# Latent attention restaged on tiles of 4 heads by 32 queries, with block-diagonal queries made on GpSimd

## The chip, the cores and the metric

The kernel runs on one core of one Trainium2 chip. The time is device microseconds of one launch; the figure before is the median of three timed runs. A further execution was taken by the hardware profiler, and all rows below come from that one.

## What is computed

A stack of two layers on x of 32 sequences x 256 tokens x 128 channels, with a layer norm after every part: a Newton-iterated attention, a top-1 expert layer, grouped-query attention, and a last part made of latent attention and a top-2 expert layer. The change is in the latent attention, per sequence (S = 256, 16 heads of 8 channels, latent 64):

```python
def _mla(h, Wq, Wdkv, Wuk, Wuv, Wo):
    q = (h @ Wq).reshape(B, S, HEADS, hd)
    c = h @ Wdkv
    k = (c @ Wuk).reshape(B, S, HEADS, hd)
    v = (c @ Wuv).reshape(B, S, HEADS, hd)
    scores = jnp.einsum('bqhd,bkhd->bhqk', q, k) / jnp.sqrt(hd)
    scores = jnp.where(causal, scores, -1e9)
    a = jax.nn.softmax(scores, axis=-1)
    return jnp.einsum('bhqk,bkhd->bqhd', a, v).reshape(B, S, D) @ Wo
x = x + _mla(_rmsnorm(x, g1), Wq, Wdkv, Wuk, Wuv, Wo)
```

## The kernel before, in words

The stages run one after the other, each in a block of its own in which every engine has its own instruction stream, ordered by hand and tied by semaphores. X (64 tiles of 128 rows) stays on chip. Stage 1 takes 0 to 2290 us of the trace, routing and the first expert layer to 2746, the grouped-query stage from 2749 to 3715, the latent stage from 3719 to 4738, routing and the second expert layer the rest.

**The grouped-query stage** (`quad_stage`, L1603, with `gqa`, L2007) handles 32 sequences. A sequence has five steps, `QUAD_ROWS` (L1579): a step holds one or two blocks of 32 queries, (7), (0,6), (1,5), (2,4), (3), and for each block only the keys that the causal mask leaves, (b+1)*32. A score tile has 4 heads x 32 queries on its partitions, and four such units stand side by side in two PSUM banks: 512 columns a bank in the middle steps. There are two slots of scores, and step j uses slot (5u + j) mod 2 for the sequence's parity u. TensorE's order in step j (L1867) is: weigh the values of step j-2 (L2061), score step j (L1844) and add the mask (L1853), turn the widened reciprocals of step j-2 (the "take", L1792), transpose the probabilities of step j-1 (L1864), then the other jobs of the step. Each job is a small piece of the next sequence's projections or of the last one's output; all jobs share two work banks and are counted by `job_made` and `job_read`. VectorE's order (L1987) is: reciprocals of the sums of step j-1 (L1985), peaks of step j (L1977), in step 0 the rows of the next sequence (L1935), then the reading half of the same jobs. ScalarE (L1909) copies the transposed probabilities of step j-1 (L1907), then makes the exponentials of step j with their sums (L1898: one activation for each unit and block, and one read of the accumulator for each). GpSimd keeps the rows (L1760) and widens the reciprocals (L2065), which the take turns, so that VectorE can copy them (L2071) and multiply them into the heads (L2078). A job whose third field is True waits until every earlier job has been read (`waits_for_last`).

**The latent stage** (`softmax_stage`, L1199, with `latent`, L2116) also handles 32 sequences, in six steps (`ATT_CHUNKS`, L1195) over three slots. A step has 128 queries on its partitions and 1024 columns of heads by keys: 8 heads x 128 keys for the first half of the queries, 4 heads x 256 keys for the second, so the only keys left out are those of the second half for the first half of the queries. The score of a step (L2186) is two matmuls of 128 x 512 against `kM`, a block-diagonal copy of the keys in which head h has its 8 rows only. SyncE fills `kM` with 16 transfers a sequence (L2180), after the keys were read out of the work bank. `weigh` (L2198) makes for each head and key block two products, one with the values and one with `head_ones`, so that the sums come out of TensorE; one reciprocal (L2204) and one multiplication (L2206) a sequence finish the heads. TensorE's order in a step (L1434) is transpose (L1430), weigh, score, mask (L1420), jobs. The jobs are the transpose of the rows (L2146, step 0), the queries and the latent (L2151 and L2152, step 1), keys and values (L2159 and L2161, step 2) and the output projection (L2210, step 4). At the start GpSimd clears `kM` and `vM` (L1334), and VectorE waits for that before its first rows (L1499, L1503).

Of the kernel before, what the change touches and what calls it, by code (L numbers as in the profile page):

```python
# [28 lines left out]
P = 128  # L29
B, N, D = 32, 256, 128  # L30
TILES = B * N // P
H = 16
# [1162 lines left out]
ATT_CHUNKS = [(0, 0, 8), (1, 0, 4), (1, 4, 4), (0, 8, 8), (1, 8, 4), (1, 12, 4)]  # L1195
ATT_STEPS = len(ATT_CHUNKS)


def softmax_stage(nc, ctx, sems, name, X, kept, centre, scale, second_scale, stats, c, kind):  # L1199

    def sb(n, shape, dt=F32):
        return ctx.enter_context(nc.sbuf_tensor(f"{name}_{n}", shape, dt))

    def ps(n, shape):
        return ctx.enter_context(nc.psum_tensor(f"{name}_{n}", shape, F32))

    rows = [sb(f"rows{u}", [P, 2, D]) for u in range(2)]
    lean_rows = [sb(f"lean_rows{u}", [P, 2, D]) for u in range(2)] if second_scale is not None else None
    TAKES = kind.takes

    TURN_FIRST = kind.slots > 2
    SLOTS, WORK, HEADS = kind.slots, kind.work_banks, kind.heads_banks
    scores = [ps(f"scores{s}", [P, 1024]) for s in range(SLOTS)]  # L1220
    heads = [ps(f"heads{s}", [P, 512]) for s in range(HEADS)]
    work = [ps(f"work{s}", [P, 512]) for s in range(WORK)]
    att = [sb(f"att{s}", [P, 1024]) for s in range(SLOTS)]
    attT = [sb(f"attT{s}", [P, 1024]) for s in range(SLOTS)]
    peak = [sb(f"peak{s}", [P, 8]) for s in range(SLOTS)]
    if TAKES:
        total = [sb(f"total{s}", [P, 8]) for s in range(SLOTS)]
        rinv = [sb(f"rinv{s}", [P, 8]) for s in range(SLOTS)]
        rwide = [sb(f"rwide{s}", [P, 512]) for s in range(SLOTS)]
    total_rows = sb("total_rows", [P, 2, D])  # L1230
    lnst = sb("lnst", [P, 2, 6])
    agg = sb("agg", [P, 2, 2])

    weights_loaded = sems(name + "_weights_loaded")
    rows_ready = sems(name + "_rows_ready")
    rows_kept = sems(name + "_rows_kept")
    job_made = sems(name + "_job_made")
    job_read = sems(name + "_job_read")
    scored = [sems(f"{name}_scored{s}") for s in range(SLOTS)]
    peak_ready = [sems(f"{name}_peak_ready{s}") for s in range(SLOTS)]  # L1240
    att_ready = [sems(f"{name}_att_ready{s}") for s in range(SLOTS)]
    if TAKES:
        rinv_ready = [sems(f"{name}_rinv_ready{s}") for s in range(SLOTS)]
        rwide_ready = [sems(f"{name}_rwide_ready{s}") for s in range(SLOTS)]
    turned = [sems(f"{name}_turned{s}") for s in range(SLOTS)]
    attT_ready = [sems(f"{name}_attT_ready{s}") for s in range(SLOTS)]
    heads_read = [sems(f"{name}_heads_read{s}") for s in range(HEADS)]
    if not TAKES:
        heads_made = sems(name + "_heads_made")
    ln_step = sems(name + "_ln_step")  # L1250

    k = kind(sb, sems, c, rows if second_scale is None else lean_rows)
    project_jobs, finish_jobs = k["project"], k["finish"]
    NP, NF = len(project_jobs), len(finish_jobs)
    PROJECT_STEPS, FINISH_STEPS = k["project_steps"], k["finish_steps"]
    PER_SLOT = ATT_STEPS // SLOTS
    PER_BANK = ATT_STEPS // HEADS if TAKES else 1

    ORDER = []
    for step in range(ATT_STEPS):  # L1260
        if TAKES:
            ORDER += [(step, 0 if step >= SLOTS else -1, "take")]
        ORDER += [(step, 1, a) for a, at in enumerate(PROJECT_STEPS) if at == step]
        ORDER += [(step, -1, a) for a, at in enumerate(FINISH_STEPS) if at == step]

    def body_jobs(first=False, last=False):
        return [job for job in ORDER if not (first and job[1] < 0 or last and job[1] > 0)]

    MISSING = len(ORDER) - len(body_jobs(first=True))

    def jobs_before(n):

        return NP if isinstance(n, int) and n == 0 else n * len(ORDER) + NP - MISSING

    def bank_before(u, first):
        return NP if first else u * len(ORDER) + NP - MISSING

    def projected(n):  # L1280

        if isinstance(n, int) and n == 0:
            return NP
        order = body_jobs(first=isinstance(n, int) and n == 1)
        return jobs_before(n - 1) + max(i for i, (_, to, _) in enumerate(order) if to == 1) + 1

    def run_step(n, u, step, first, last, run, kinds=("take", "other")):

        for i, (at, to, a) in enumerate(body_jobs(first, last)):
            if at == step and ("take" if a == "take" else "other") in kinds:  # L1290
                run(n + to if to else n, u if to == 0 else 1 - u, jobs_before(n) + i,
                    (bank_before(u, first) + i) % WORK, to == 1, a, step)

    def run_tail(run):
        index = jobs_before(B - 1) + len(body_jobs(last=True))
        left = ([("take", step) for step in range(SLOTS)] if TAKES else []) + [(a, ATT_STEPS) for a in range(NF)]
        for i, (a, step) in enumerate(left):
            run(B - 1, (B - 1) % 2, index + i, (bank_before(1, False) + len(body_jobs(last=True)) + i) % WORK,
                False, a, step)

    def bodies(eng, body):

        body(0, 0, 0, first=True)
        body(1, 1, 0)
        with eng.Fori(1, B // 2 - 1) as i:
            body(i * 2, 0, i)
            body(i * 2 + 1, 1, i)
        body(B - 2, 0, B // 2 - 1)
        body(B - 1, 1, B // 2 - 1, last=True)

    def behind(n, u, j, lag):

        return (n, u, j - lag) if j >= lag else (n - 1, 1 - u, j - lag + ATT_STEPS)

    def exists(j, lag, first):
        return j >= lag or not first

    def used(n, j):

        return n * PER_SLOT + j // SLOTS  # L1320

    with nc.Block() as block:

        @block.sync
        def _(sp):
            for dst, src in k["loads"]:
                sp.dma_start(dst, src).then_inc(weights_loaded, 16)
            if k["spread"]:
                k["spread"](sp, job_read, projected, bodies)

        @block.gpsimd
        def _(pool):
            for zeros in k["zeros"]:
                pool.memset(zeros, 0.0).then_inc(k["zeroed"], 1)  # L1334

            def keep(n, u):
                pool.wait_ge(rows_ready, n + 1)
                pool.tensor_copy(kept[:, bass.ds(n * 2, 2), :], rows[u][:, :, :]).then_inc(rows_kept, 1)

            def widen(n, u, j):  # L1340

                s = j % SLOTS
                half, h0, nh = ATT_CHUNKS[j]
                pool.wait_ge(rinv_ready[s], used(n, j) + 1)
                if not (isinstance(n, int) and n == 0 and j < SLOTS):

                    pool.wait_ge(att_ready[s], used(n, j) + 1)
                out = rwide[s][:, 0:nh * k["head_dim"]].rearrange("p (h d) -> p h d", h=nh)
                pool.tensor_tensor(out, broadcast_last(rinv[s][:, 0:nh], k["head_dim"]),
                                   broadcast_middle(c["ones"][:, 0:k["head_dim"]], nh), ALU.mult)\  # L1350
                    .then_inc(rwide_ready[s], 1)

            def body(n, u, i, first=False, last=False):
                if first:
                    keep(0, 0)
                if not last:
                    keep(n + 1, 1 - u)
                if TAKES:
                    for j in range(ATT_STEPS):
                        widen(n, u, j)  # L1360

            bodies(pool, body)

        @block.tensor
        def _(pe):
            pe.wait_ge(weights_loaded, 16 * len(k["loads"]))
            pe.wait_ge(c["const_step"], CONSTANTS)

            def job(n, u, index, b, is_p, a, step):
                if a == "take":  # L1370

                    j = (step - SLOTS) % ATT_STEPS
                    s = j % SLOTS
                    pe.wait_ge(job_read, index + 1 - WORK)
                    pe.wait_ge(rwide_ready[s], used(n, j) + 1)
# [9 lines left out]
                elif not (isinstance(index, int) and index < WORK):  # L1385
                    pe.wait_ge(job_read, index + 1 - WORK)
# [1189 lines left out]
```

## Time and profile before

| | us |
|---|---|
| median of 3 runs | 5306.59 |
| lowest and highest run | 5293.24, 5334.29 |
| profiled execution | 5287.05 |
| its span | 5285.5 |
| TensorE busy | 4246.7 (80%) |
| VectorE busy | 3097.2 (59%) |
| ScalarE busy | 2936.3 (56%) |
| GpSimd busy | 355.5 (7%) |

Times within the trace count from the span's start. Busy time is the union of an engine's instructions. An instruction's duration includes its way through the engine, so a row of pipelined matmuls is best read from the start of one group to the start of the next. The profile names engines PE (TensorE), PEld (its weight loads), DVE (VectorE), ACT (ScalarE), POOL (GpSimd), SP (SyncE, which issues the transfers).

### The profile page before, as it was taken

The page shows a single profiled execution, that of the slowest core. Times are in us where ns is not written, and L with a number is a line of the kernel's source. Part 1 is how long each engine was busy: PE and PEld are TensorE (multiplying, and loading weights), DVE is VectorE, ACT ScalarE, POOL GpSimd, SP SyncE. Part 2 cuts the span into 40 slices and gives each one's busy share as a digit, 9 for nine tenths or more (in the row PEclk, how much of TensorE's full clock was granted, in tenths as well). Part 3 has the DMA queues.
Part 4 walks back from the last instruction along what each step waited for, and adds up shares of the span by engine and source line. Part 5 has one row for each costly group of instructions (what it writes and reads, how often), then busy time and mean ns, then how long its engine had stood idle before and what let it go on. Part 6 is the DMA issues. An engine that isn't in the chain of part 4 may idle for free. (4 is left out here: it accounts for less than half of the span.)

```text
span 5285.5 us, 97828 instructions
## 1 busy us (share of the span) xinstructions
PE 4246.7 (80%) x34164; PEld 3163.3 (60%) x34164; DVE 3097.2 (59%) x10467; ACT 2936.3 (56%) x6423; POOL 355.5 (7%) x457
## 2 busy tenths in 40 slices
PE   6878777777777788753809999999699999988998
PEld 4555555555555555553708787888455555566775
DVE  5777777787787777840036666665344444444444
ACT  5776677777777776721305555555355555553222
POOL 0000000000000000014151111111000000000000
PEclk9888899999999988956959999999899999997999
DMA  0000000000000000101210000000000000000001
GB/s 14 10 10 9 9 8 7 9 9 9 9 9 9 9 9 6 47 6 62 75 45 13 15 12 15 12 15 13 6 5 4 4 5 4 4 4 16 0 0 32
DMA packets 131991, 74.27 MB, mean 14 GB/s; under 512 B 55520, under 2 KB 125920, under 8 KB 131808
## 3 DMA queue, kind: packets, MB, share of 16 engines
q1 hardware_dynamic: 125792, 58.70, 4.3%
q0 software_dynamic: 6016, 13.64, 0.9%
q8 instruction: 53, 0.87, 0.1%
q14 instruction: 130, 1.06, 0.1%
HBM read 25.93 MB, written 18.87 MB: 8 GB/s over the span
## 5 line engine op out<-in xcount | busy, mean ns | idle before, releaser
L568 ACT ACTIVATE s_root<-s_dist,ones 128x1024 f32<-128x1024 f32 x720 | 797.5, 1113 | 544.5 <-PE s_dist L490 541.1
L639 DVE BATCH_NORM_STATS2 s_st<-s_w 128x6 f32<-128x512 f32 (+7 forms) x2048 | 791.6, 446 | 333.0 <-ACT s_w L575 330.2
L490 PE MATMUL s_dist<-s_step_hi,ident_h 128*128 128x512 f16 (+7 forms) x2048 | 380.7, 306 | 491.6 <-DVE s_step_hi L655 491.2
L575 ACT ACTIVATE s_w<-s_root 128x512 f32<-128x512 f32 x1152 | 661.8, 621 | 18.3
L1467 ACT ACTIVATE mla_att<-mla_scores,mla_peak 128x128 f32<-128x128 f32 (+1 forms) x1024 | 340.4, 429 | 476.3 <-DVE mla_peak L1539 476.3
L490 PEld LDWEIGHTS s_dist<-s_step_hi,ident_h 128*128 128x128 f16 x2048 | 159.5, 104 | 631.7 <-DVE s_step_hi L655 591.6
L1539 DVE TENSOR_REDUCE mla_peak<-mla_scores 128x4 f32<-128x1024 f32 (+1 forms) x192 | 234.8, 1223 | 492.2 <-PE mla_scores L1420 492.2
L2186 PE MATMUL mla_scores<-mla_kM,mla_qT 128*128 128x512 f32 x768 | 384.2, 623 | 13.1 <-DMA mla_kM<-mla_kT 13.1
L1898 ACT ACTIVATE gqa_att<-gqa_scores,gqa_peak 128x256 f32<-128x256 f32 (+7 forms) x1024 | 375.3, 405 | 21.7 <-DVE gqa_peak L1977 21.7
L1907 ACT ACTIVATE gqa_attT<-gqa_scores 128x512 f32<-128x512 f32 (+1 forms) x320 | 160.2, 552 | 399.7 <-PE gqa_scores L1864 399.7
L490 PE MATMUL s_dist<-s_step_lo,ident_h 128*128 128x512 f16 (+7 forms) x2048 | 375.7, 303 | 0.0
L490 PE MATMUL s_dist<-s_lam,ident 128*128 128x512 f32 (+7 forms) x1024 | 314.0, 449 | 42.5 <-DVE s_lam L627 42.3
L2396 ACT ACTIVATE s_hid<-s_hid_ps 128x1024 f32<-128x1024 f32 x128 | 131.1, 1024 | 325.8 <-PE s_hid_ps L2360 325.8
L2413 DVE SCALAR_TENSOR_TENSOR s_acc<-s_out_ps,s_part,s_acc 128x128 f32<-128x128 f32 x512 | 144.1, 343 | 269.3 <-PE s_out_ps L2372 267.3
L451 PE MATMUL s_heads<-s_vX,s_wT 128*128 128x33 f32 (+1 forms) x2304 | 290.6, 281 | 1.8 <-ACT s_wT L582 0.7
L451 PEld LDWEIGHTS s_heads<-s_vX,s_wT 128*128 128x128 f32 x2304 | 280.3, 198 | 19.4 <-DVE s_om L681 11.1
L2372 PEld LDWEIGHTS s_out_ps<-s_w,s_hid 128*128 128x128 f32 x2048 | 248.6, 192 | 60.7 <-issue 60.7
L490 PEld LDWEIGHTS s_dist<-s_lam,ident 128*128 128x128 f32 x1024 | 183.9, 203 | 150.1 <-DVE s_lam L627 71.0
L1977 DVE TENSOR_REDUCE gqa_peak<-gqa_scores 128x4 f32<-128x1024 f32 (+7 forms) x256 | 183.7, 749 | 142.8 <-PE gqa_scores L1853 142.8
L2360 PE MATMUL s_hid_ps<-hT_all,s_w 128*128 (+1 forms) x512 | 243.1, 598 | 22.9 <-DMA s_w<-in_L_ffn_w 22.9
L2372 PE MATMUL s_out_ps<-s_w,s_hid 128*128 128x128 f32 x2048 | 249.1, 275 | 0.0
L490 PEld LDWEIGHTS s_dist<-s_step_lo,ident_h 128*128 128x128 f16 x2048 | 181.1, 103 | 99.6 <-issue 13.3
(245 smaller groups left out, 7896.8 us busy)
## 6 DMA issues: line engine op xcount, KB each, us to landing
s_qM<-s_qT SPq DMA_DIRECT2D x512, 8.0 KB
mla_kM<-mla_kT SPq DMA_DIRECT2D x512, 8.0 KB
gqa_vX<-gqa_vX SPq DMA_DIRECT2D x64, 96.0 KB, 2.1
slots<-s_slot_zeros SPq DMA_DIRECT2D x8, 640.0 KB, 6.1
s_rows<-slots SPq DMA_DIRECT2D x40, 128.0 KB, 2.1
done<-s_res POOLq DMA_DIRECT2D x40, 128.0 KB, 2.2
s_xin<-in_L_attn_x SPq DMA_DIRECT2D x32, 128.0 KB, 2.2
s_xres<-in_L_attn_x SPq DMA_DIRECT2D x32, 128.0 KB, 2.1
```

What stands on the lines that cost most here:

```text
L451: last = pe.matmul(heads[:, to * VW:(to + wide) * VW], block, values, start=begins, stop=True, skip_group_check=True)
L490: last = pe.matmul(interleaved(dist[s], mu)[:, at:at + keys, :], identity[:, :], broadcast_middle(values[:, unit:unit + 2], keys), start=F ...
L568: act.activation(root[s][:, :], dist[s][:, :], ACT.Abs_reciprocal_sqrt, bias=c["ones"][:, 0:1])\
L575: act.activation(w[s][:, part], root[s][:, part], ACT.Square).then_inc(w_ready[s], 1)
L639: last = dve.bn_stats(st[s][:, unit:unit + 2, :].rearrange("p h c -> p (h c)"), w[s][:, at:at + 2 * keys_of(b)])
L1467: last = act.activation(att[s][:, a * keys:(a + 1) * keys], scores[s][:, a * keys:(a + 1) * keys], ACT.Exp, bias=peak[s][:, a:a + 1], accu ...
L1539: dve.tensor_reduce(peak[s][:, 0:nh], scores[s][:, :].rearrange("p (h k) -> p h k", h=nh), AX.X, ALU.max, negate=True).then_inc(peak_ready ...
L1898: last = act.activation(att[s][:, at:at + keys], scores[s][:, at:at + keys], ACT.Exp, bias=peak[s][:, unit:unit + 1], accum_out=total[s][: ...
L1977: last = dve.tensor_reduce(k["by_unit"](peak[s], r), source, AX.X, ALU.max, negate=True)
L2186: pe.matmul(out[:, b * 512:(b + 1) * 512], qT[u][:, half * P:(half + 1) * P], kM[u][:, h0 + b * per:h0 + (b + 1) * per, 0:keys], start=Tru ...
L2360: last = pe.matmul(hid_ps[v][:, b, :], w1[:, e, b * P:(b + 1) * P], hT_all[:, bass.ds(i * SPAN, SPAN)], start=True, stop=True)
L2372: last = pe.matmul(out_ps[v][:, t, :], hid[v][:, b, t * P:(t + 1) * P], w2[:, e, b, :], start=(b == 0), stop=(b == FB - 1), skip_group_che ...
```

## The change

`softmax_stage` goes, and the latent stage is run by `quad_stage`. Its scores then have the grouped-query form: four units of 4 heads x 32 queries, five steps, two slots, 64 rows of contraction for each half of the array (heads 0 to 7 and 8 to 15). In place of block-diagonal keys there are block-diagonal queries `qM`: eight GpSimd multiplications a sequence, each of 128 x 256 elements, multiply the queries by a column of a 0/1 mask, `head_mask`. The 16 transfers of keys go. The six transfers of the stage that lay shifted values side by side in `vX` now run for the latent stage too. Sums come from the accumulator reads, the reciprocals are widened on GpSimd against a 0/1 pattern `own`, turned on TensorE and copied by VectorE; VectorE then multiplies and adds up over four head positions. Probabilities and values are weighed with 32 columns of weights for each of the four units. The output projection moves from step 4 to step 3. GpSimd makes the parts of the next sequence after it widened steps 2, 3 and 4 (three, three and two parts); it first waits, ahead of widening step 2, until the queries were read. Score of step 0 waits for all eight. The stage's semaphores are now its own, cleared at its end with a barrier.

```diff
-ATT_CHUNKS = [(0, 0, 8), (1, 0, 4), (1, 4, 4), (0, 8, 8), (1, 8, 4), (1, 12, 4)]
-ATT_STEPS = len(ATT_CHUNKS)
-def softmax_stage(nc, ctx, sems, name, X, kept, centre, scale, second_scale, stats, c, kind):
...
+    head_of = sb("head_of", [P, H])
+    head_mask = c["head_mask"] = sb("head_mask", [P, H // 2])
...
+            def part_queries(u, parts):
+
+                for x in parts:
+                    k["part_queries"](pool, u, x).then_inc(queries_ready[u], 1)
+
             def body(n, u, i, first=False, last=False):
                 if first:
                     keep(0, 0)
+                    if k["query_parts"]:
+                        pool.wait_ge(job_read, queries_projected(0))
+                        part_queries(0, range(k["query_parts"]))
                 if not last:
                     keep(n + 1, 1 - u)
                 for j in range(STEPS):
+                    if k["query_parts"] and not last and j == min(k["query_steps"]):
+                        pool.wait_ge(job_read, queries_projected(n + 1))
                     widen(n, u, i, j)
+                    if k["query_parts"] and not last and j in k["query_steps"]:
+                        part_queries(1 - u, k["query_steps"][j])
...
                 if j == 0:
                     pe.wait_ge(job_read, projected(n))
-                    if k["spread"]:
-                        pe.wait_ge(k["spread_done"][u], (i + 1) * k["spread_count"])
+                    if k["query_parts"]:
+                        pe.wait_ge(queries_ready[u], (i + 1) * k["query_parts"])
...
+            dve.tensor_reduce(head_of[:, :], c["ident"][:, :].rearrange("p (h d) -> p h d", d=DH), AX.X, ALU.add)\
+                .then_inc(patterns_made, 1)
+            dve.wait_ge(patterns_made, 2)
+            dve.tensor_tensor(head_mask[:, :], head_of[:, 0:H // 2], head_of[:, H // 2:H], ALU.add)
...
-        kM = [sb(f"kM{u}", [P, H, N]) for u in range(2)]
-
-        vM = [sb(f"vM{u}", [P, 2, 4, 4 * (4 * DH + DH)]) for u in range(2)]
+
+        qM = [sb(f"qM{u}", [P, 2, BLOCKS, 4, QB]) for u in range(2)]
+        vX = [sb(f"vX{u}", [P, 8, 4, 4 * DH]) for u in range(2)]
...
-                for h in range(H):
-                    rows_of = slice(h * DH, (h + 1) * DH)
-                    sp.dma_start(kM[u][rows_of, order(h), :], kT[u][rows_of, :]).then_inc(spread_done[u], 16)
...
+        def part_queries(pool, u, x):
+
+            return pool.tensor_scalar(qM[u][:, x // 4, :, x % 4, :],
+                                      qT[u][:, :].rearrange("p (b q) -> p b q", q=QB),
+                                      c["head_mask"][:, x:x + 1], None, ALU.mult)
+
+        def weigh(pe, out, r, mu, q, values, turned, first):
+            m = 2 * mu + q
+            return pe.matmul(out[m * QB:(m + 1) * QB, r * P:(r + 1) * P], values[:, m, :], turned, start=first, stop=True,
+                             tile_position=(0, m * QB), skip_group_check=True)
...
+        def take_heads(dve, n, u, s, j, heads):
+            rows_of = QUAD_ROWS[j]
+            columns = len(rows_of) * P
+            dve.tensor_tensor(scaled[:, 0:columns], heads[:, 0:columns], rsumsT[s][:, 0:columns], ALU.mult)\
+                .then_inc(scaled_ready, 1)
+            dve.wait_ge(scaled_ready, n * STEPS + j + 1)
+            to = blocks_of(oT[u][:, :].rearrange("p (a b q) -> p a b q", a=1, q=QB), rows_of).squeeze(1)
+            return dve.tensor_reduce(to, scaled[:, 0:columns].rearrange("p (r g q) -> p r q g", g=4, q=QB), AX.X, ALU.add)
...
+            "query_parts": 8, "query_job": 1, "query_steps": {2: range(0, 3), 3: range(3, 6), 4: range(6, 8)},
...
-            "finish_steps": [4],
+            "finish_steps": [3],
...
-        with ExitStack() as inner:
-            softmax_stage(nc, inner, sems, "mla", X, rows3, stats, rstd, both, stats, c, latent(dram["mla"]))
+        with own_semaphores(nc) as own, ExitStack() as inner:
+            quad_stage(nc, inner, own, "mla", X, rows3, stats, rstd, both, stats, c, latent(dram["mla"]))
```

## Rows read from the trace of the kernel before

**Rows 1.** Windows (stage 1, grouped-query, latent): length, busy PE PEld DVE ACT POOL, clock.

```profile
25.00:2275.00 2250.00, 1713.80 (x11795) 1252.38 (x11796) 1736.71 (x7039) 1618.61 (x2312) 0.00 (x0) 0.93 0.04 11
...
2900.00:3600.00 700.00, 663.16 (x6675) 564.17 (x6675) 430.83 (x954) 396.26 (x1765) 113.15 (x143) 1.00 0.05 13
3900.00:4600.00 700.00, 646.18 (x6662) 410.11 (x6661) 315.19 (x597) 377.07 (x1002) 9.27 (x23) 0.99 0.02 4
```

**Rows 2.** The waits, latent stage, 3900:4600: us in total, times, longest.

```profile
POOL rows L1338 <- DVE mla_lean_rows L1503: 697.6, 23, 31.4
...
PE mla_work L2146 <- DVE mla_lean_rows L1503: 53.8, 23, 2.3
```

**Rows 3.** The tile mla_kM: waits that its transfers ended, us, times.

```profile
  DMA mla_kM<-mla_kT: 13.1, 1
```

**Rows 4.** Timeline, grouped-query stage, one sequence: start, us, engine, line.

```profile
3002.08 0.18 DVE L1985 RECIPROCAL gqa_rinv<-gqa_total 128x4 f32<-128x4 f32 x1 [0.40 <-ACT gqa_att L1898]
...
3002.24 1.14 PE L1844 MATMUL gqa_scores<-gqa_kT,gqa_qT 64*128 64x256 f32 x8
...
3002.34 0.61 POOL L2065 TENSOR_TENSOR gqa_rwide<-gqa_rinv,ones 128x256 f32<-128x256 f32 x1 [2.01 <-DVE gqa_rinv L1985]
...
3004.72 0.59 DVE L1935 TENSOR_SCALAR gqa_rows<-X,stats,rstd 128x128 f32 x2
...
3005.74 0.66 PE L2061 MATMUL gqa_heads<-gqa_attT,gqa_vX 128*64 128x128 f32 x8
...
3006.32 1.39 PE L1844 MATMUL gqa_scores<-gqa_kT,gqa_qT 64*128 64x224 f32 x16
...
3009.64 1.99 PE L2036 MATMUL gqa_work<-gqa_xT,gqa_wq 128*128 128x256 f32 x8 [0.61 <-DVE gqa_rsumsT L2071]
...
3027.14 0.72 PE L1844 MATMUL gqa_scores<-gqa_kT,gqa_qT 64*128 64x128 f32 x8
...
3028.40 0.20 DVE L1985 RECIPROCAL gqa_rinv<-gqa_total 128x8 f32<-128x8 f32 x1 [1.59 <-ACT gqa_att L1898]
...
3031.48 0.18 DVE L1985 RECIPROCAL gqa_rinv<-gqa_total 128x4 f32<-128x4 f32 x1 [0.38 <-ACT gqa_att L1898]
```

**Rows 5.** The timeline, latent stage, one sequence.

```profile
4000.26 0.34 DVE L1499 TENSOR_SCALAR mla_rows<-X,stats,rstd 128x128 f32 x1
...
4001.03 0.34 DVE L1503 TENSOR_SCALAR mla_lean_rows<-X,stats,both 128x128 f32 x1
...
4007.22 0.60 PE L2151 MATMUL mla_work<-mla_hT,mla_wq 128*128 128x256 f32 x2
...
4007.75 0.65 PE L2152 MATMUL mla_work<-mla_hT,mla_wdown 128*64 128x256 f32 x2
...
4012.53 0.70 PE L2159 MATMUL mla_work<-mla_cT,mla_wuk 64*128 64x256 f32 x2
...
4013.07 0.60 PE L2161 MATMUL mla_work<-mla_wuv,mla_cT 64*128 64x128 f32 x4
...
4018.89 0.45 PE L2198 MATMUL mla_heads<-mla_attT,mla_vM 128*32 128x128 f32 x8
...
4019.57 0.44 PE L2198 MATMUL mla_heads<-mla_attT,head_ones 128*32 128x128 f32 x8
...
4021.97 0.61 PE L2210 MATMUL mla_work<-mla_wo,mla_oT 128*128 128x128 f32 x4
```

**Rows 6.** Groups by line and form, grouped-query stage, 2900:3600, GpSimd.

```profile
L2065 POOL TENSOR_TENSOR gqa_rwide<-gqa_rinv,ones 128x256 f32<-128x256 f32 x48 | 29.5, 614 | 77.9 <-DVE gqa_rinv L1985 77.9
...
L1760 POOL COPY X<-gqa_rows 128x256 f32 x24 | 9.6, 398 | 60.9 <-DVE gqa_rows L1935 60.9
```

**Rows 7.** The timeline, start of the latent stage.

```profile
3728.79 0.35 DVE L1499 TENSOR_SCALAR mla_rows<-X,stats,rstd 128x128 f32<-128x128 f32 x1 [9.58 <-POOL mla_vM L1334]
...
3737.41 10.82 SPq L2180 DMA_DIRECT2D mla_kM<-mla_kT  x16
3749.51 0.50 PEld L2186 LDWEIGHTS mla_scores<-mla_kM,mla_qT 128*128 128x128 f32 x2 [13.34 <-issue]
```

More of the change, by code:

```diff
@@ L1650, in quad_stage @@
     v_spread = [sems(f"{name}_v_spread{u}") for u in range(2)]
+    queries_ready = [sems(f"{name}_queries_ready{u}") for u in range(2)]
     ln_step = sems(name + "_ln_step")
@@ L1684, in projected, with queries_projected @@
         return jobs_before(n - 1) + max(i for i, (_, to, _) in enumerate(order) if to == 1) + 1
+    def queries_projected(n):
+        if isinstance(n, int) and n == 0:
+            return k["query_job"] + 1
+        order = body_jobs(first=isinstance(n, int) and n == 1)
+        return jobs_before(n - 1) + order.index((PROJECT_STEPS[k["query_job"]], 1, k["query_job"])) + 1
     def run_step(n, u, i, step, first, last, run, kinds=("take", "other")):
@@ L2118, in latent @@
     LATENT = 64
-    def order(h):
-        return h % 4 * 4 + h // 4
     def kind(sb, sems, c, rows):
@@ L2165, in take_kv @@
         def take_kv(dve, w, u):
[L2166 to L2169 removed]
+            dve.tensor_copy(vX[u][:, 0:2, :, :].rearrange("p t m d -> p t (m d)"),
+                            w[:, N:2 * N].rearrange("p (t n) -> p t n", t=2))
             return dve.tensor_copy(kT[u][:, :], w[:, 0:N])
[L2172 to L2181 removed]
@@ L2183, in score @@
-        def score(pe, u, half, h0, nh, keys, out):
-            per = 512 // keys
-            for b in range(2):
-                pe.matmul(out[:, b * 512:(b + 1) * 512], qT[u][:, half * P:(half + 1) * P],
-                          kM[u][:, h0 + b * per:h0 + (b + 1) * per, 0:keys], start=True, stop=False,
-                          skip_group_check=True)
-        def weigh(pe, u, j, half, h0, nh, attT, out):
-            for kb in range(half + 1):
-                for a in range(nh):
-                    m, g = divmod(h0 + a, 4)
-                    col = (a * (half + 1) + kb) * P
-                    for which, values in enumerate((vM[u][:, kb, g, 32 * m:32 * m + 32], c["head_ones"][:, m, :])):
-                        at = which * N + half * P
-                        last = pe.matmul(out[32 * g:32 * g + 32, at:at + P], values, attT[:, col:col + P],
-                                         start=(j == 0 and a < 4 and which == 0), stop=False,
-                                         tile_position=(0, 32 * g), skip_group_check=True)
-            return last
```

374 lines of the change are left out of this document (27 added, 347 removed).

## The prediction

> **What bounds the kernel now.** I read the windows first, to see which engine fills the latent stage, then the waits in it, then the timeline of one sequence, and last the same in the grouped-query stage, since the change moves the latent stage onto that stage's program. In 700 us of the latent stage TensorE is busy 646.2, ScalarE 377.1 and VectorE 315.2 [rows 1]: TensorE bounds it. GpSimd keeps rows once a sequence: 23 waits of 697.6 us in all [rows 2] and its own 9.3 us of work [rows 1] make 706.9 / 23 = 30.7 us a sequence. TensorE has one wait worth the name in that time, 53.8 / 23 = 2.3 us for the next sequence's rows [rows 2]. The 16 transfers of keys, though they take SyncE 10.8 us to issue [rows 7], held TensorE up once in the whole stage, for 13.1 us [rows 3], at its start. So taking the transfers away is worth something once; what can change the 30.7 is the new order of the work.
>
> **The change part by part.** All sums are made against the profiled execution, 5287.05 us; the median of the three runs shown is 19.5 above it.
>
> *Work that goes.* With keys cut block by block a sequence has 4 x 1152 = 4608 score columns where it had 6 x 1024 = 6144, so 36 transposes for 48, and a quarter less to exponentiate. Weighing has 12 products of half, block and values, in 4 units, two passes each: 96 instructions where there were 192, since the sums come from ScalarE's accumulators now. 32 of them, as the latent stage issues them, take from 4018.89 to 4019.57 + 0.44, that is 1.12 us [rows 5], so 8, 16 and 24 take 0.28, 0.56 and 0.84.
>
> *Work that comes, and its cover.* The accumulator reads: the grouped-query stage has the same 32 exponentials with reads and the same copies, and its ScalarE is busy 396.3 of 700 us [rows 1] in sequences of 29.4 us (3002.08 to 3031.48 [rows 4]), 16.6 us each; that lies beside TensorE as long as a sequence takes more. VectorE gets copy, multiplication and addition for five tiles and loses a reciprocal and a multiplication; in the grouped-query stage it is busy 430.8 of 700 [rows 1], so I cost it at nothing but for the one copy that TensorE waits for, which is in the steps below. Without that cover each of its ten multiplications and additions would cost some tenths of a us (0.34 is one of VectorE's operations on 128 columns [rows 5]). The six transfers of values are issued in step 2 and needed two steps into the next sequence; they run in the grouped-query stage without a row of waits.
>
> *The chain that is left.* TensorE would no longer be full, so I go from one step's score to the next. In the grouped-query stage score(1) begins at 3006.32 and the job behind its transposes at 3009.64, held by VectorE's copy of the take [rows 4]: a head of 3.32 us, in which mask, peaks and copy lie. Every latent job but the first waits for the last reading in the same way, so steps 1 to 3 get this head, then the job, then weighing:
> - Step 0: in the grouped-query stage score(0) to score(1) is 6.32 - 2.24 = 4.08 [rows 4], set by peaks, the next sequence's rows, their transpose and weigh. The latent stage makes two kinds of rows, 4000.26 to 4001.03 + 0.34 = 1.11 us [rows 5] for 0.59 [rows 4], so + 0.52; weighing 8 is 0.28 for 0.66, so - 0.38. 4.2.
> - Step 1: 3.32 + queries and latent, 4007.22 to 4007.75 + 0.65 = 1.18 [rows 5], + 0.56 = 5.1.
> - Step 2: 3.32 + keys and values, 4012.53 to 4013.07 + 0.60 = 1.14 [rows 5], + 0.84 = 5.3.
> - Step 3: 3.32 + output projection, 0.61 [rows 5], + 0.84 = 4.8.
> - Step 4: from score(4) at 3027.14 to the reciprocal of its sums at 3031.48 is 4.34 [rows 4]. There the new wait begins.
>
> *The new wait.* Score(0) of the next sequence waits for eight parts of queries, and GpSimd makes the last two after it widened step 4, so after the exponentials of step 4 and their reciprocal. In the grouped-query stage score(0) starts 0.16 us after the start of that reciprocal (3002.08 to 3002.24) and widening 0.26 after it [rows 4]. Now: 0.26, widening of 128 columns, two parts, and 0.1 to hand over. Widening of 256 columns takes 0.614 [rows 6]; for half I take 0.40, an estimate. No row shows GpSimd multiplying by a column. A copy of the same 128 x 256 takes 0.398 and a product of two tensors 0.614 [rows 6]; it cannot be below nothing, and I take 0.5, between, as it has one tensor and a column as inputs. So 0.26 + 0.40 + 1.0 + 0.1 = 1.76, and step 4 is 4.34 + 1.76 = 6.1; with 0.398 or 0.614 a part it is 5.9 or 6.3. Behind the wait in TensorE's queue stand the take and the transposes of step 4; ScalarE's copy of step 4 waits for those, and VectorE's peaks of step 0 for the score. GpSimd's other wait, ahead of widening step 2, is for a reading that VectorE does a step earlier, so I cost it at nothing; were it late, the take of step 2 would be late by as much.
>
> The Trainium skill, "GPSIMD Engine Reference", section "Engine selection", says that elementwise products belong on VectorE, that GpSimd is about half as fast with two inputs and near line rate with one. By that a part is the copy's 0.398 rather than my 0.5, and a sequence 0.2 us shorter, some 6 us in all.
>
> *Sum.* 4.2 + 5.1 + 5.3 + 4.8 + 6.1 = 25.5 us. TensorE's clock: it was granted 1.00 and 0.99 where it was busy 95% and 92%, and 0.93 in stage 1, where it is busy 1713.8 of 2250, 76% [rows 1]. On this chain stand scores (1.14, 1.39 and 0.72 [rows 4], and about 1.25 for each of the two between), jobs (2.9) and weighing (2.5), about 11 us. At 0.93 they take 0.8 longer. 26.3 us a sequence, 4.4 less than 30.7, and 32 x 4.4 = 141.
>
> *Start and end.* VectorE waited 9.58 us for `kM` and `vM` to be cleared, and from the first transfer to the first score were 3749.51 - 3737.41 = 12.1 us [rows 7]. `vX` has 1024 columns where `kM` and `vM` have 5376 and weights have to land anyway, so 1 to 3 us of the first; eight parts of 0.5 take 4 us, part of it beside keys and values, so 8 to 10 of the second; a barrier at the end costs about 1 (an estimate; 0 to 2). Together 11 less, 8 to 13. In all 152: 5135 for the profiled execution, 5155 for the median.
>
> **The rivals.**
> 1. *The last parts hide.* If widening and parts were done by the time TensorE comes to score(0), step 4 is 4.34 + 0.16 = 4.5 and a sequence 24.7: 32 x 6.0 + 11 = 203 less, 5104. Against it stands GpSimd's order; for it, that TensorE could be late itself, as it is at 3002.24.
> 2. *The clock falls further.* With waits in steps 0 and 4 TensorE could be granted 0.75, between stage 1's 0.93 and the lower of its two levels, 0.5 of full. The 11 us then take 3.7 longer: 29.2 a sequence, 32 x 1.5 + 11 = 59 less, 5248. The 2.3 us wait before [rows 2] left 0.99 [rows 1], which speaks against it. The Trainium skill, "TensorE: Matmul & The Clock Gate", section "HAM oscillation", says that idle stretches between bursts are paid again, as the burst behind them runs at the lower clock; a 0.75 is what this would look like.
> 3. *GpSimd becomes the bound, and the kernel slower.* GpSimd widens step 3 once its sums' reciprocal begins, 3028.40 - 3027.14 = 1.26 us into step 4 [rows 4]; behind that stand three parts, widening step 4 and two more. Step 4 is then 1.26 + 0.26 + 0.614 + 0.40 + 0.1 = 2.63 + 5 x a part, once a part is over 0.8, and a sequence 26.3 - 6.1 + 2.63 = 22.8 + 5 x a part. It decides at 1.6 us a part, where the 4.4 a sequence and the 11 of the start are gone; at 2 us it is 32.8, so 32 x 2.1 - 11 = 56 more, 5363. For it: the operation is in no row. Against: 0.398 and 0.614 [rows 6] for the same size.
> 4. *The change doesn't free TensorE.* 64-row scores, five takes and twice as many score instructions could cost what transposes and weighing give back; then 30.7 stays, and only the 11 are won: 5296. Against: the heads of 3.32 are read from that very program [rows 4].
>
> **How the numbers follow.** Forecast 0.63, rivals 0.12, 0.13, 0.06, 0.06. A measurement of this kernel tells about 1% (53 us, 5254) from no change. The forecast, rival 1 and eight of rival 2's thirteen lie below: 0.83 faster. Rival 4 and the other five: 0.11 the same. Rival 3: 0.06 slower. The range runs from 5085 (rival 1 with 0.6 of the clock's 0.8 back, 32 x 0.6 = 19 below 5104) to 5255, which takes in rival 2; left out are rivals 3 and 4 and the ends of 1 and 2. The likeliest case alone is 5113 to 5203, 25.0 to 27.8 us a sequence.
>
> **What would show it.** Right: a latent stage some 150 us shorter, sequences of 26.3; score(0) waiting about 1.6 us longer for GpSimd than the grouped-query stage's; step 4 the longest; parts of 0.4 to 0.6; TensorE busy some 70 to 75%; a clock of 0.9 to 0.97 there; first score within 20 us of the stage's start. Wrong: parts over 1 us; a clock under 0.85; VectorE named as releaser of TensorE in steps 1 to 3 for more than the copy; stages other than this one longer.

## The result, and the profile after

| | before | after |
|---|---|---|
| median of the runs, us | 5307.36 (5293.24 to 5334.29, 4 runs) | 5225.27 (5211.12 to 5256.93, 4 runs) |
| profiled execution, us | 5287.05 | 5225.71 |
| its span, us | 5285.5 | 5224.1 |

The ratio of the runs is 0.987, 95% interval 0.983 to 0.991: the kernel is faster, clear of the noise, but by less than 2%. The medians of the table are 82 us apart (1.5%) where 152 were forecast. The time is inside the range (5085 to 5255) and above the likeliest case's own (5113 to 5203).

The stages first. From the first transfer of its weights to the router's first rows the latent stage took 4740.46 - 3719.47 = 1021.0 us before and 4677.39 - 3746.48 = 930.9 after: 90 less. The grouped-query stage, from its first score to its last, took 929.5 and 929.3. Its first score begins at 2769.20 and 2796.51, so ahead of it, where the code is the same, the profiled execution after lost 27 us; that is why the two spans differ by only 61. In the ten traces of this document that start lies between 2738 and 2808, with no order by edit. So the latent stage is read by itself.

Windows of the kernel after, stage 1 and the latent stage (columns as in [rows 1]):

```profile
25.00:2275.00 2250.00, 1747.97 (x11695) 1273.77 (x11696) 1722.11 (x6961) 1599.51 (x2287) 0.00 (x0) 0.91 0.04 11
...
3900.00:4600.00 700.00, 528.31 (x5698) 401.88 (x5689) 414.17 (x1116) 414.36 (x1827) 254.59 (x349) 0.87 0.03 7
```

TensorE is busy 528 of 700 us where it was 646 [rows 1]: it no longer fills the stage, as forecast. Its granted clock is 0.87 where it was 0.99; the forecast had 0.93. VectorE is busy 414 us, ScalarE 414 and GpSimd 255, so none of them fills it either, and what is left is a chain: each engine waits in turn for another's result.

The start, from the timeline of the kernel after:

```profile
3746.48 0.35 SPq L1362 DMA_DIRECT2D mla_wq<-in_L_ffn_Wq  x1
...
3758.08 7.24 POOL L1805 TENSOR_SCALAR mla_qM<-mla_qT,mla_head_mask 128x256 f32<-128x256 f32 x8 [3.99 <-DVE mla_cT L1789]
...
3765.46 2.08 PE L1480 MATMUL mla_scores<-mla_kT,mla_qM 64*128 64x256 f32 x8 [5.36 <-POOL mla_qM L1805]
```

From the first transfer to the first score are 19.0 us; before, 3749.51 [rows 7] - 3719.47 = 30.0. The forecast's 11 us came, though the eight parts took 7.24 us and not 4. Of them 3.4 lie ahead of VectorE's first rows (9.3 us after the first transfer before, 5.9 after; forecast 1 to 3) and 7.7 behind them (forecast 8 to 10): two small misses that cancel.

One sequence of the kernel after, step 4 and what surrounds it, from the timeline:

```profile
4001.09 2.08 PE L1480 MATMUL mla_scores<-mla_kT,mla_qM 64*128 64x256 f32 x8 [3.26 <-POOL mla_qM L1805]
...
4003.66 0.83 PE L1500 MATMUL mla_scores<-ident,mla_att 128*128 128x128 f32 x4
...
4020.98 0.71 PE L1480 MATMUL mla_scores<-mla_kT,mla_qM 64*128 64x128 f32 x8
...
4022.44 0.20 DVE L1624 RECIPROCAL mla_rinv<-mla_total 128x8 f32<-128x8 f32 x1 [0.18 <-ACT mla_att L1534]
...
4022.73 0.62 POOL L1815 TENSOR_TENSOR mla_rwide<-mla_rinv,mla_own 128x256 f32<-128x256 f32 x1 [1.69 <-DVE mla_rinv L1624]
...
4023.32 2.72 POOL L1805 TENSOR_SCALAR mla_qM<-mla_qT,mla_head_mask 128x256 f32<-128x256 f32 x3
...
4025.18 0.18 DVE L1624 RECIPROCAL mla_rinv<-mla_total 128x4 f32<-128x4 f32 x1 [0.51 <-ACT mla_att L1534]
...
4026.01 0.40 POOL L1815 TENSOR_TENSOR mla_rwide<-mla_rinv,mla_own 128x128 f32<-128x128 f32 x1
4026.39 1.82 POOL L1805 TENSOR_SCALAR mla_qM<-mla_qT,mla_head_mask 128x256 f32<-128x256 f32 x2
...
4028.35 2.08 PE L1480 MATMUL mla_scores<-mla_kT,mla_qM 64*128 64x256 f32 x8 [3.68 <-POOL mla_qM L1805]
```

Two things are to be seen. Widening of step 4 has its sums at 4025.36 and starts only at 4026.01: the three parts of step 3 keep GpSimd until then, so GpSimd works without a pause from 4022.73 to 4028.21, and TensorE waits 3.68 us. And the score behind the wait takes 2.08 us for the 1.14 that the same eight instructions take in the grouped-query stage [rows 4]: half clock, for most of it. How far this reaches differs. In 16 of 31 sequences step 1 takes 6.2 to 7.2 us, and its score is at half clock too, as in the row below (2.56 for 1.39); in the other 15, as in the sequence above, step 1 takes 4.97. Seven or eight of a kind follow on each other.

```profile
3800.17 2.56 PE L1480 MATMUL mla_scores<-mla_kT,mla_qM 64*128 64x224 f32 x16
```

The tile of the queries, kernel after (shortest, median and longest in ns; then who waited for it, us and times):

```profile
L1805 POOL TENSOR_SCALAR mla_qM<-mla_qT,mla_head_mask x256: 913/923/933, 3758.1 to 4644.7; 128x256 f32<-128x256 f32 x128
...
  PE mla_scores L1480: 115.0, 32
```

A part is 0.923 us. The forecast took 0.5 and had 0.398 and 0.614 as its ends.

The table sets the steps, from the start of one step's score to the next's, beside the forecast; means over 31 sequences, from the starts of the score rows in the timelines. Clock is that of 600 us of the stage (3900 to 4500, in the last row 3750 to 4350, as that kernel's latent stage ends near 4400).

| us | step 0 | 1 | 2 | 3 | 4 | sequence | clock |
|---|---|---|---|---|---|---|---|
| forecast | 4.2 | 5.1 | 5.3 | 4.8 | 6.1 | 25.5, with the clock 26.3 | 0.93 |
| after | 5.58 | 5.87 | 5.02 | 4.58 | 7.35 | 28.40 | 0.86 |
| early steps | 4.68 | 5.05 | 4.98 | 4.58 | 4.73 | 24.02 | 0.98 |
| product with the mask | 5.13 | 6.13 | 5.02 | 4.58 | 6.13 | 26.99 | 0.86 |
| fill before the wait | 4.38 | 5.78 | 5.09 | 4.58 | 7.30 | 27.12 | 0.95 |
| transfers, no parts | 4.40 | 5.66 | 5.28 | 4.58 | 3.78 | 23.70 | 0.94 |
| constant, no mask | 5.60 | 6.30 | 5.03 | 4.58 | 6.93 | 28.44 | |
| early and product | 4.40 | 5.61 | 5.25 | 4.58 | 3.74 | 23.58 | 0.95 |
| rows first | 4.63 | 5.66 | 4.99 | 4.58 | 7.38 | 27.24 | 0.87 |
| early, product, rows first | 2.87 | 5.61 | 4.99 | 4.58 | 3.73 | 21.78 | 1.00 |

After against forecast: step 0 + 1.4, step 1 + 0.8, step 2 - 0.3, step 3 - 0.2, step 4 + 1.25, less the 0.8 that the forecast held for the clock: 2.1 us a sequence. That is 32 x 2.1 = 67 us, beside the 62 that the stage is short of the forecast in these traces (152 - 90) and the 70 of the medians (152 - 82).

### The profile page after: what moved, and what is told of

Read it like the earlier page. It is cut to its first block and busy times, and to the rows that moved or that the text cites. A ratio compares the mean times of both kernels' runs of the same rounds, so it can differ in the third digit from the quotient of the medians.

```text
span 5224.1 us, 96726 instructions
## 1 busy us (share of the span) xinstructions
PE 4074.1 (78%) x32180; PEld 3142.1 (60%) x32180; DVE 3194.2 (61%) x11088; ACT 2942.3 (56%) x7383; POOL 658.0 (13%) x871
## 5 line engine op out<-in xcount | busy, mean ns | idle before, releaser
L490 PE MATMUL s_dist<-s_step_hi,ident_h 128*128 128x512 f16 (+7 forms) x2048 | 395.8, 315 | 470.5 <-DVE s_step_hi L655 470.3
L1534 ACT ACTIVATE mla_att<-mla_scores,mla_peak 128x256 f32<-128x256 f32 (+7 forms) x1024 | 373.7, 401 | 21.5 <-DVE mla_peak L1616 21.3
L1543 ACT ACTIVATE mla_attT<-mla_scores 128x512 f32<-128x512 f32 (+1 forms) x320 | 166.7, 553 | 362.0 <-PE mla_scores L1500 361.1
L490 PE MATMUL s_dist<-s_lam,ident 128*128 128x512 f32 (+7 forms) x1024 | 324.5, 461 | 40.6 <-DVE s_lam L627 40.2
L1480 PE MATMUL mla_scores<-mla_kT,mla_qM 64*128 64x256 f32 (+7 forms) x2048 | 233.4, 370 | 115.0 <-POOL mla_qM L1805 115.0
L1616 DVE TENSOR_REDUCE mla_peak<-mla_scores 128x4 f32<-128x1024 f32 (+7 forms) x256 | 183.4, 748 | 228.3 <-PE mla_scores L1489 228.2
L841 POOL COPY X<-route_rows 128x256 f32 (+1 forms) x32 | 12.9, 402 | 2353.6 <-DVE route_rows L816 2353.5
L1480 PEld LDWEIGHTS mla_scores<-mla_kT,mla_qM 64*128 64x128 f32 x2048 | 184.7, 220 | 157.8 <-issue 100.7
```

The source lines that it names most:

```text
L490: last = pe.matmul(interleaved(dist[s], mu)[:, at:at + keys, :], identity[:, :], broadcast_middle(values[:, unit:unit + 2], keys), start=F ...
L1480: pe.matmul(scores[s][:, to:to + keys], k["queries"](u, q, b)[dims, :], k["keys"](u, q)[dims, 0:keys], start=(x == 0 and q == 0), stop=Fal ...
L1534: last = act.activation(att[s][:, at:at + keys], scores[s][:, at:at + keys], ACT.Exp, bias=peak[s][:, unit:unit + 1], accum_out=total[s][: ...
L1543: act.activation(attT[s][:, part], scores[s][:, part], ACT.Copy).then_inc(attT_ready[s], 1)
L1616: last = dve.tensor_reduce(k["by_unit"](peak[s], r), source, AX.X, ALU.max, negate=True)
```

## The experiments

The theory to test (A): GpSimd's parts make TensorE wait, and the clock that the wait costs makes steps 0 and 1 long too. Against it stand B (step 0 is VectorE's chain, not the clock) and C (GpSimd remains a bound and an edit only moves its delay); later D (ScalarE bounds the sequence by now). Ratios are against runs of the kernel before on the same chip.

### Early steps

```
-            "query_parts": 8, "query_job": 1, "query_steps": {2: range(0, 3), 3: range(3, 6), 4: range(6, 8)},
+            "query_parts": 8, "query_job": 1, "query_steps": {2: range(0, 8)},
```

> All eight parts of queries are made right behind the widening of step 2; nothing else moves. Theory A (the wait and its echo): the excess over the forecast is GpSimd's two parts of 0.92 us behind the exponentials of step 4, and the lower clock in steps 0 and 1 is the echo of the idle time that this wait gives TensorE. Then the parts end 0.62 + 8 x 0.92 = 8.0 us after step 3's reciprocal of step 2, some 4.7 us into step 4: step 4 takes 4.6 to 4.9 us for 7.3, step 0 4.3 for 5.4 to 5.8, step 1 5.0 for 5.0 to 7.2, a sequence 23.6 to 24.2 for 28.4, the kernel 5075 to 5100 for 5225, the granted clock of the stage over 0.95 for 0.87. Theory B (step 0 is long because of VectorE's peaks and two kinds of rows, not because of the clock): step 4 falls as in A, step 0 stays at 5.4, a sequence 25 to 26, the kernel 5130 to 5150. Theory C (GpSimd is the bound: eight parts and five widenings in a row only move the delay to the widenings of steps 3 and 4, and their takes hold TensorE up): a sequence stays above 27 us, the kernel above 5185.

Measured: 5101.86 us, ratio 0.961 (0.953 to 0.969), 2 us above what A expected; 24.02 us a sequence. GpSimd and score(0) in the timeline of this kernel:

```profile
4010.98 7.23 POOL L1805 TENSOR_SCALAR mla_qM<-mla_qT,mla_head_mask 128x256 f32<-128x256 f32 x8
4018.18 0.98 POOL L1815 TENSOR_TENSOR mla_rwide<-mla_rinv,mla_own 128x256 f32<-128x256 f32 x2
...
4018.27 1.13 PE L1480 MATMUL mla_scores<-mla_kT,mla_qM 64*128 64x256 f32 x8 [0.78 <-POOL mla_qM L1805]
```

The parts have the same length and the same count; they stand only earlier. The wait falls from 3.68 to 0.78, score(0) runs at full clock (1.13), and steps 0 and 1, which the edit doesn't touch, fall by 0.9 and 0.8. That is A's pattern. Of C something is left: score(0) still starts when the last part ends, and two widenings wait for it.

### Product with the mask in place of the column

```
-            return pool.tensor_scalar(qM[...], qT[...], c["head_mask"][:, x:x + 1], None, ALU.mult)
+            return pool.tensor_tensor(qM[...], qT[...],
+                                      c["head_mask"][:, x:x + 1].unsqueeze(2).to_broadcast([P, BLOCKS, QB]),
+                                      ALU.mult)
```

> The parts stay where the change put them, but each is a product of two tensors, the mask column broadcast over the elements, in place of a multiplication by a column. Theory A: the operation's form costs the 0.92 us; the widening of 256 columns, a product of two tensors, takes 0.61, so a part does too, step 4 takes 6.1 to 6.3 us for 7.3, a sequence 25.8 to 27.2 for 28.4, as the clock still falls in the wait of about 2.4 us or not; the kernel 5140 to 5185. Rival (the scattered 32-element pieces of the output cost it, or VectorE's use of the memory): a part stays near 0.9 and the kernel at 5225.

Measured: 5146.19 us, ratio 0.974 (0.967 to 0.982). The part in this kernel:

```profile
L1805 POOL TENSOR_TENSOR mla_qM<-mla_qT,mla_head_mask x256: 612/614/617, 3701.3 to 4542.1; 128x256 f32<-128x256 f32 x128
```

A part is 0.614, to the ns GpSimd's product of this size [rows 6], and step 4 is 6.13. The forecast's own sum with this price, 4.34 + 0.26 + 0.40 + 2 x 0.614 + 0.1, is 6.33. So the formula of step 4 was sound at that price, its 0.40 for widening 128 columns included (4026.01 in the kernel after), and what failed was the price in it. Steps 0 and 1 stay long (5.13, 6.13): with the wait that is left, 74.8 us in 32 times or 2.3 each, the granted clock is 0.86 as before the edit.

### Constant in place of the column

```
-                                      c["head_mask"][:, x:x + 1], None, ALU.mult)
+                                      1.0, None, ALU.mult)
```

> The changed kernel with each part multiplied by the constant 1 and not by a column of the mask: same operation, same 128 x 256 elements in and out, same layout; the mask is left out, so the queries are not block-diagonal. If the column operand is what a part pays for, a part falls from 0.92 to about the 0.40 of GpSimd's copy of this size, step 4 to about 5.7 and the kernel to 5110 to 5150. If it is the operation itself (or the layout written, which the product of two tensors wrote in 0.61), a part stays at 0.85 to 0.95 and the kernel within 1% of 5225.

Measured: 5241.73 us in one run, within 1% of 5225. The part in this kernel:

```profile
L1805 POOL TENSOR_SCALAR mla_qM<-mla_qT x256: 837/848/861, 3767.6 to 4654.9; 128x256 f32<-128x256 f32 x128
```

The column is worth 0.075 of the 0.923 us; the operation itself costs 0.848, more than the product of two tensors that writes the same layout. At 0.848 rival 3's formula gives 2.63 + 5 x 0.848 = 6.87 for step 4, and it is 6.93. Why this operation costs more than the product of two tensors no run here shows. The sequence is no shorter for it (28.44): step 1 took 0.43 more, in this one run.

### Fill before the wait

```
                     if k["query_parts"]:
+                        for x in range(24):
+                            pe.transpose(scores[s][:, x % 8 * P:(x % 8 + 1) * P], c["ident"][:, :], c["ident"][:, :])
                         pe.wait_ge(queries_ready[u], (i + 1) * k["query_parts"])
```

> As the change, but TensorE makes 24 transposes of the identity, about 2.6 us, into the free score banks before it waits for the queries; nothing reads them. Theory A: the wait stays (step 4 7.3 us), but the clock no longer falls in it: step 0 4.3 us for 5.4 to 5.8, step 1 5.0 for up to 7.2, a sequence 26.2 for 28.4, the kernel 5150 to 5165, granted clock of the stage 0.95 or more. Theory B (step 0 is VectorE's chain, the clock costs next to nothing): steps 0 and 1 as they were, a sequence 28 to 28.5, the kernel 5215 to 5235.

Measured: 5174.05 us, ratio 0.976 (0.969 to 0.983), 9 us above what A expected. Added work made the kernel faster than the changed one: the two ratios' intervals just meet, at 0.983, and in the traces a sequence takes 27.12 for 28.40. Step 1 of one sequence, and the fill and the score behind it in the next, in this kernel's timeline:

```profile
4000.83 1.91 PE L1502 MATMUL mla_scores<-ident,mla_att 128*128 128x128 f32 x8
...
4018.33 2.84 PE L1475 MATMUL mla_scores<-ident 128*128 128x128 f32 x24
4022.00 1.14 PE L1482 MATMUL mla_scores<-mla_kT,mla_qM 64*128 64x256 f32 x8 [0.82 <-POOL mla_qM L1807]
```

Step 4 is as long as before the edit (7.30), score(0) starts on the same release, and takes 1.14 instead of 2.08; step 0 falls from 5.58 to 4.38. Nothing but TensorE's pace differs, so B is out for the excess of step 0: its 1.2 us were the clock. Step 1 fell by only 0.1, against the expectation: in 20 of 31 sequences the half clock now stands there alone, as in the first row, where the transposes of step 1 take 1.91 us for 1.04.

### Transfers in place of the parts

Sixteen transfers a sequence, issued by SyncE as the kernel before issued those of the keys, write the blocks; both query tiles are cleared once at the start.

```
+                    sp.wait_ge(job_read, queries_projected(n))
+                    for h in range(H):
+                        k["move_queries"](sp, u, h).then_inc(queries_ready[u], 16)
...
-            "query_parts": 8, "query_job": 1, "query_steps": {2: range(0, 3), 3: range(3, 6), 4: range(6, 8)},
+            "query_parts": 0, "query_dmas": H, "query_job": 1, "move_queries": move_queries,
```

> The new tiles with the block-diagonal queries made by 16 transfers a sequence, issued by SyncE once the queries are read, in place of GpSimd's eight parts; the query tiles are cleared once at the start. Theory A: the transfers are issued in about 10.6 us and land by some 3 us into step 4, so score(0) waits for nothing but the values of step 3: step 4 4.0 to 4.6 us, step 0 4.3, steps 1 to 3 as in the change, a sequence 22.8 to 23.8, and the start some 8 us longer; the kernel 5070 to 5095. Rival (22 transfers a sequence in one queue, 14 us of issue, are late for the score or for the values): TensorE waits for transfers, a sequence 26 us or more, the kernel 5160 or more.

Measured: 5094.7 us, ratio 0.963 (0.957 to 0.969). With GpSimd out of the chain step 4 is 3.78, 3.6 us less and below the 4.0 to 4.6 expected, so the whole of its length over that was GpSimd's. The rival fell: transfers held the score up once for long, by 11.1 us at the start. What remains is in step 0 and 1 of this kernel's timeline:

```profile
4006.89 0.44 PE L1784 MATMUL mla_work<-ident,mla_lean_rows 128*128 128x128 f32 x2 [1.65 <-DVE mla_lean_rows L1582]
...
4007.61 1.79 PE L1484 MATMUL mla_scores<-mla_kT,mla_qM 64*128 64x224 f32 x16
...
4009.74 1.91 PE L1504 MATMUL mla_scores<-ident,mla_att 128*128 128x128 f32 x8
```

TensorE waits 1.65 us for the next sequence's rows, and behind that the score takes 1.79 (1.39 in [rows 4]) and the transposes 1.91 (1.04 one step on). This led to the runs with the rows moved.

### Early steps and product together

The first two edits in one kernel.

> The two edits that each helped, together: all eight parts behind step 2's widening, and each part a product with the broadcast mask (0.61 us). Theory A (GpSimd's wait and its echo in the clock are the whole difference): the parts end some 5 us after step 2's widening, before TensorE comes to score(0), so step 4 is 3.6 to 3.9 us, as where the transfers made the queries, and POOL's wait for mla_qM goes to under 5 us in the stage. Step 0 is 4.4, steps 2 and 3 are 5.0 and 4.6. Step 1 is 5.0 if the clock holds and 5.7 if it falls behind the wait for the rows in step 0, as it did with transfers. 22.7 to 23.6 us a sequence, kernel 5060 to 5095, not above the version with early steps alone. Rival C (GpSimd stays a bound): widening of step 3 comes late by the time of the parts, the take of step 3 is late with it, and the kernel is no faster than with early steps alone (5102).

Measured: 5069.16 us, ratio 0.957 (0.950 to 0.963). The eight parts end at 4014.48, with the widening of step 3 right behind them, and score(0) begins without a wait (timeline of this kernel):

```profile
4009.87 4.61 POOL L1805 TENSOR_TENSOR mla_qM<-mla_qT,mla_head_mask 128x256 f32<-128x256 f32 x8
...
4014.46 0.61 POOL L1816 TENSOR_TENSOR mla_rwide<-mla_rinv,mla_own 128x256 f32<-128x256 f32 x1
...
4016.34 1.13 PE L1480 MATMUL mla_scores<-mla_kT,mla_qM 64*128 64x256 f32 x8
```

A held but for step 2, which took 5.25 for 5.0: it is long in the sequences in which step 1 is. Step 1 is again on its slow side (5.61). C fell. The sequence equals that with transfers, 23.58 for 23.70: GpSimd's queries can cost nothing, by order and form alone.

That the wait for the rows is what slows step 1 is not shown. TensorE's waits for them from 3900 to 4500 (us in total, times, longest), with early steps alone and here:

```profile
PE mla_work L1780 <- DVE mla_lean_rows L1578: 35.6, 25, 1.7
...
PE mla_work L1780 <- DVE mla_lean_rows L1578: 41.3, 25, 1.7
```

With early steps alone they are nearly as long, a wait for the parts stands beside them, and step 1 is still 5.05.

### Rows first

```
+                    if j == 0 and not last:
+                        if not first:
+                            dve.wait_ge(rows_kept, n)
+                        normalise_rows(n + 1, 1 - u)
                     peaks(n, u, i, j)
-                    if j == 0 and not last:
-                        if not first:
-                            dve.wait_ge(rows_kept, n)
-                        normalise_rows(n + 1, 1 - u)
                     run_step(n, u, i, j, first, last, job)
```

> The changed kernel with the rows alone moved ahead of step 0's peaks; the parts stay as they are. While TensorE waits 3.7 us for the parts VectorE stands idle for 5.3 us, so the rows cost nothing there. Theory A: step 4 stays 7.3, step 0 falls from 5.6 to 4.4 to 4.8, what is left of it above 4.4 being score(0) at half clock; step 1 stays between 5.0 and 6; the kernel is 25 to 45 us below the changed one, 5180 to 5200. Rival D (steps 0 and 1 are long by ScalarE or by the peaks and not by the rows and the clock): step 0 stays above 5.2, kernel within 15 us of 5225.

Measured: 5153.23 us, ratio 0.973 (0.965 to 0.981). Step 4 stayed 7.38 and step 0 fell to 4.63, as A had it; D, with a step 0 above 5.2, fell. The kernel fell by 72 us and not by 25 to 45: 32 x 1.16 = 37 are the latent stage's, and 929.3 - 902.5 = 27 came from the grouped-query stage, which shares the program and for which I had forecast nothing.

### All three

Early steps, the product with the mask and rows first, in one kernel.

> As the one before (early steps, product with the mask), and VectorE normalises the next sequence's rows ahead of step 0's peaks, not behind them; the grouped-query stage runs the same program and gets the same edit. TensorE waits 1.65 us in step 0 for these rows, and behind that wait score(1) and the transposes of step 0 ran at half clock (1.79 and 1.91 us for 1.39 and 1.04) where transfers made the queries. Theory A (that wait sets step 0, and the clock in step 1 is its echo): the wait goes under 0.6 us, step 0 falls from 4.4 to 3.4 to 3.8, step 1 is 5.0 in most sequences, a sequence takes 21.4 to 22.4, and the kernel is 25 to 55 us below the one before from the latent stage alone; the grouped-query stage can only gain. Rival D (the wait is only where ScalarE's exponentials show, since they bound the sequence by now): TensorE waits as long for ScalarE's copies instead, a sequence stays within 0.3 us of the one before, kernel within 15 us.

Measured: 4983.33 us, ratio 0.942 (0.935 to 0.949), the fastest kernel here. Step 0 in its timeline:

```profile
4003.00 0.60 PE L1500 MATMUL mla_scores<-ident,mla_att 128*128 128x128 f32 x4
4003.54 0.44 PE L1780 MATMUL mla_work<-ident,mla_lean_rows 128*128 128x128 f32 x2
...
4004.48 1.39 PE L1480 MATMUL mla_scores<-mla_kT,mla_qM 64*128 64x224 f32 x16
...
4006.05 1.24 PE L1500 MATMUL mla_scores<-ident,mla_att 128*128 128x128 f32 x8
4008.22 0.70 PE L1784 MATMUL mla_work<-mla_hT,mla_wq 128*128 128x256 f32 x2 [0.93 <-DVE mla_rsumsT L1822]
```

The wait for the rows is gone, score(1) runs at full clock, and step 0 is 2.87, below the 3.4 to 3.8 that A expected. D is out as it was put, since the sequence is 1.8 us shorter and not 0.3. Step 1 is a miss: 5.61 for 5.0. It is not the clock, which was granted in full through the stage (first row below). In step 1 VectorE's peaks stand behind the reciprocals of step 0, which wait for ScalarE's exponentials; the copy that TensorE waits for comes behind the peaks:

```profile
3750.00:4350.00 600.00, 513.33 (x6344) 391.63 (x6346) 465.91 (x1241) 466.66 (x2040) 210.22 (x389) 1.00 0.03 9
...
4006.01 0.48 ACT L1534 ACTIVATE mla_att<-mla_scores,mla_peak 128x256 f32<-128x256 f32 x1
...
4006.61 0.18 DVE L1624 RECIPROCAL mla_rinv<-mla_total 128x4 f32<-128x4 f32 x1 [0.18 <-ACT mla_att L1534]
...
4006.71 1.26 DVE L1616 TENSOR_REDUCE mla_peak<-mla_scores 128x4 f32<-128x896 f32 x2
...
4007.88 0.28 DVE L1822 COPY mla_rsumsT<-mla_work 128x128 f32<-128x128 f32 x1
```

The peaks begin 2.23 us after score(1), for 1.64 in the kernel after, and TensorE's job 3.74 for 3.19. So part of what step 0 gained comes back in step 1, by way of ScalarE; no run removes that wait. The sequence, 21.78, is where it was expected. Of the 86 us below the kernel without this edit 32 x 1.80 = 58 are the latent stage's and 926.3 - 902.5 = 24 the grouped-query stage's.

## Why the prediction was right and wrong

- **TensorE no longer the bound, the start 11 us shorter:** right (75% busy, 19.0 us to the first score), the start by two misses that cancel. No run separates the 1 us put down for the barrier.
- **Heads of 3.32 in steps 1 to 3, read from the grouped-query stage:** right within 0.3 us. At full clock step 1 is 4.97 for 5.1, step 2 is 5.0 for 5.3, step 3 is 4.58 for 4.8. Rival 4 fell with this. Step 0 at full clock is 4.4 for 4.2.
- **The failed step, "No row shows GpSimd multiplying by a column ... I take 0.5":** it measured 0.923, above both ends of its range. Once a part is over 0.8, GpSimd and not ScalarE's exponentials sets step 4, and then five parts count, not two. Rival 3 had this sum: 2.63 + 5 x 0.923 = 7.25, and step 4 is 7.35. It had the formula and the threshold right, and the part stayed below the 1.6 us at which the kernel becomes slower (its 5363 kept the start of parts of 0.5 us, so it was too low). The miss of the price is 1.25 us a sequence, 40 us in all.
- **The Trainium skill, "GPSIMD Engine Reference", section "Engine selection"**, has GpSimd near line rate with one input. For this multiplication the trace disagrees: 0.848 with a constant and 0.923 with a column, against 0.398 for the copy and 0.614 for two inputs.
- **The second failed step, the clock:** I spread 0.93 evenly over 11 us of TensorE's work and priced it at 0.8 us. It fell where the wait is: the score behind 3.68 us of waiting took 2.08 for 1.14, and in 16 of 31 sequences half clock went on into step 1. The 11 us also leave out the weighing of step 4 (0.84) and the transposes in the heads, which at half clock took 1.91 for 1.04. The price is 1.2 us in step 0 (shown by the fill) and on average 0.9 in step 1 (5.87 for 4.97), 2.1 in all, 1.3 more than forecast. That the 0.9 hang on the same wait is not shown: step 1 stays long with the fill (5.78) and where score(0) waits for nothing (5.61). I let a 2.3 us wait that left 0.99 [rows 2, 1] speak against rival 2; but with the product with the mask a wait of 2.3 us left 0.86, so the length of a wait alone does not tell. What else does stays open: in that kernel and in this one more waits stand beside the long one, and with the parts early and cheap and the rows' wait gone the clock was 1.00. Rival 2's mechanism was there, at 0.87 and not 0.75. The Trainium skill, "TensorE: Matmul & The Clock Gate", section "HAM oscillation", says that bursts behind idle stretches are paid at the lower clock; the trace agrees (2.08 for 1.14), and the fill, which took the idle stretch away and the wait not, bears it out.
- **The range:** it reached 5255 to take in rival 2's clock alone. That 5225 lies inside is luck in part, as the price of a part, which the range left at 0.398 to 0.614, made 40 of the 67 us.
- **Rival 1, the last parts hide:** not in this kernel, but within reach of it. With early steps and the cheaper form step 4 is 3.74, below even its 4.5, as TensorE then starts score(0) ahead of the last sums.

So the change saves what its steps 1 to 3 and its start promised, and falls 67 us short: 40 go to the price of a part and 42 (32 x 1.3) to the clock beyond the forecast's 0.8, and some 15 come back, as at full clock steps 1 to 3 are shorter than forecast and step 0 is longer. The forecast's 152 us lay in the change: with the parts made early and as products it saves 231 us by its ratio (5303.87 x 0.0435).

## What to carry to other kernels

An operation that no row shows wants a range beyond its nearest relatives, and the sum worked out at the range's far end: here a threshold at 0.8 us turned two parts on the path into five. An engine that gets new work on a chain should do it as soon as its input is there, not spread over the steps up to the deadline: here that alone took step 4 from 7.35 to 4.73. And a wait of TensorE is to be priced with the half-clock work behind it: beyond the forecast the wait cost 40 us here, and the clock 42.

## What the runs showed of the hardware

On GpSimd multiplying 128 x 256 by a constant takes 0.848 us, by a column of 128 values 0.923, and by a second tensor 0.614, even where that tensor is the same column broadcast: the form with the smaller input is the slower one. On TensorE 24 transposes without a use, 2.84 us in an idle stretch, made the kernel 1% faster than it was without them (0.976 against 0.987 of the kernel before, intervals that just meet), as the score behind them ran in 1.14 us and not 2.08.
